# Softmax row sums in a fused transformer kernel: one product and ScalarE's logarithm and exponential in place of transposes, VectorE and GpSimd

**Profiler page.** How to read it: one execution, slowest core, us unless ns; L and a number is a source line. 1 busy time by engine, 2 the same in 40 slices (tenths; PEclk the granted TensorE clock), 3 DMA queues, 4 the chain that set the end, 5 groups by cost and what they waited for, 6 DMA issues and landing times. The chain is left out here.

```text
span 4178.0 us, 51797 instructions
## 1 busy us (share of the span) xinstructions
PE 3549.6 (85%) x17261; PEld 2100.9 (50%) x17261; DVE 3332.0 (80%) x3710; ACT 2515.8 (60%) x3575; POOL 2757.6 (66%) x2024
## 2 busy tenths in 40 slices
PE   5698888989999898989898898989999898989513
PEld 3363645646474655646473554647464554636201
DVE  4514788979898888979897897979888897979694
ACT  3345566767567576757666676657667676756431
POOL 0132766768686776768685776769586776769563
PEclk9698999999999999999999999999999999999756
DMA  4630201203030211203020211203030211203000
GB/s 170 249 104 16 86 31 51 71 16 107 1 107 16 82 41 51 71 16 107 6 102 17 72 50 40 82 6 117 1 106 16 71 51 35 87 6 102 0 5 5
DMA packets 69441, 247.83 MB, mean 59 GB/s; under 512 B 9600, under 2 KB 10112, under 8 KB 68736
## 3 DMA queue, kind: packets, MB, share of 16 engines
q1 hardware_dynamic: 66816, 235.28, 16.7%
q10 hardware_dynamic: 2304, 8.39, 0.5%
HBM read 212.19 MB, written 31.46 MB: 58 GB/s over the span
## 5 line engine op out<-in xcount | busy, mean ns | idle before, releaser
L680 POOL TENSOR_TENSOR kept<-kept,hb 128x512 f32<-128x512 f32 x640 | 811.4, 1301 | 67.9 <-DVE hb L1940 67.7
L1931 DVE TENSOR_TENSOR_SCAN hb<-ps,hb 128x512 f32<-128x512 f32 x640 | 745.0, 1205 | 17.5 <-ACT ps L1388 12.5
L942 PE MATMUL ps<-hid_bhi,wring 128*128 128x512 f32 x1536 | 629.3, 410 | 72.2 <-issue 55.7
L942 PE MATMUL ps<-hid_blo,wring 128*128 128x512 f32 x1536 | 621.5, 405 | 0.0
L1388 ACT ACTIVATE ps<-kept,a_neg 128x512 f32<-128x512 f32 x640 | 423.1, 691 | 174.4 <-DVE hb L1931 174.4
L942 PE MATMUL ps<-hid_ahi,wring 128*128 128x512 f32 x1280 | 517.1, 404 | 8.0 <-POOL hid_alo L695 8.0
L648 POOL TENSOR_TENSOR kept<-kept,hb 128x1024 f32<-128x1024 f32 x128 | 300.4, 2364 | 323.2 <-DVE hb L1875 297.9
L942 PE MATMUL ps<-hid_alo,wring 128*128 128x512 f32 x1280 | 504.8, 394 | 0.0
L2003 DVE TENSOR_REDUCE room<-ps 128x4 f32<-128x2048 f32 (+3 forms) x256 | 375.1, 1486 | 111.4 <-PE ps L1118 99.1
L633 POOL TENSOR_SCALAR_AFFINE_SELECT room<-room 128x512 f32<-128x512 f32 x256 | 221.3, 877 | 353.0 <-ACT room L1595 352.8
L1940 DVE TENSOR_TENSOR hb<-hb,ps 128x512 f32<-128x512 f32 x640 | 404.0, 673 | 0.2
(11 more groups left out here) (200 smaller groups left out, 7449.8 us busy)
## 6 DMA issues: line engine op xcount, KB each, us to landing
wring<-w_hi SPq DMA_DIRECT2D x352, 512.0 KB, 3.3
kept<-in_wffn SPq DMA_DIRECT2D x22, 512.0 KB, 6.2
w_hi<-wring SPq DMA_DIRECT2D x22, 512.0 KB, 6.9
w_lo<-wrest SPq DMA_DIRECT2D x22, 512.0 KB, 5.1
xn<-in_x_fm SPq DMA_DIRECT2D x17, 512.0 KB, 3.5
out_fm<-xc ACTq DMA_DIRECT2D x16, 512.0 KB, 5.3
room<-in_wmod SPq DMA_DIRECT2D x2, 1536.0 KB, 8.1
win<-in_win SPq DMA_DIRECT2D x1, 1024.0 KB, 8.4
```

What stands on the lines that cost most here:

```text
L680: pool.tensor_tensor(acc[:, m, :], acc[:, m, :], hb[:, s % 8, :], ALU.add).then_inc(acc_done, 1)
L942: mm = pe.matmul(bank(bk), wring[:, r % 3, at + k * P:at + (k + 1) * P], src[i][:, k, :], start=(k == 0 and i == 0), stop=(k == K - 1 and ...
L1931: dve.tensor_tensor_scan(hb[:, s % 8, :], bank(2 + m % 2), hb[:, s % 8, :], 0.0, ALU.mult, ALU.add).then_inc(scanned, 1)
```

**Timings so far.**

| | before |
|---|---|
| median of three runs | 4182.8 us (4182.35 to 4186.44) |
| the profiled execution | 4179.75 us, span 4178.0 us |
| TensorE busy | 3549.6 us (85%) |
| VectorE busy | 3332.0 us (80%) |
| GpSimd busy | 2757.6 us (66%) |
| ScalarE busy | 2515.8 us (60%) |
| granted TensorE clock, mean | 0.933 of full speed |

**Reference program.**

```python
dot = jnp.einsum('bqhs,bkhs->bhqk', q, k) * scalefactor
causal = jnp.triu(jnp.ones((t, t), dtype=bool), k=1)
dot = jnp.where(causal, -jnp.inf, dot)
attn = jax.nn.softmax(dot, axis=-1)
out = jnp.einsum('bhqk,bkhs->bqhs', attn, v).reshape(b, t, e)
return out @ Wu.T
```

**Change tried.** The selecting matrix becomes 128x128, so that one product leaves each head's sum on all 32 rows of that head. ScalarE takes the logarithm of the bank and writes the exponential of its negative back to the bank. The reciprocal, the repeating copy and the transposes are gone from VectorE, GpSimd and TensorE. `invert_sums` stands on ScalarE behind `exp_probs(1, 0)`, `exp_probs(2, 1)`, `exp_probs(3, 1)` and `copy_out(3)` for the four quads. The places of `row_sums` and `weigh` in their queues stay.

```diff
-        sum_sel = sb("sum_sel", [P, 4])
+        sum_sel = sb("sum_sel", [P, P])
...
-            def spread_sums(quad):
-                if att:
-                    pool.wait_ge(o_inverted, since(o_inverted, quad + 1))
-                    if quad >= 1:
-                        pool.wait_ge(o_turned, since(o_turned, quad))
-                    pool.tensor_copy(o_rep.rearrange("p t (g r) -> p (t g) r", r=32),
-                                     o_rec[:, :, None].to_broadcast([P, TT * 4, 32])).then_inc(o_spread, 1)
...
             def row_sums(quad):
                 if att:
                     pe.wait_ge(o_copied, since(o_copied, quad + 1))
-                    for i in range(TT):
-                        mm = pe.matmul(bank(4)[:, 4 * i:4 * i + 4], o_sb[:, quad, i * P:(i + 1) * P], sum_sel[:, :], start=True, stop=True)
-                    mm.then_inc(o_summed, 1)
-
-            def turn_sums(quad):
-                if att:
-                    pe.wait_ge(o_spread, since(o_spread, quad + 1))
-                    for i in range(TT):
-                        mm = pe.transpose(bank(4)[:, i * P:(i + 1) * P], o_rep[:, i, :], ident[:, :])
-                    mm.then_inc(o_turned, 1)
+                    pe.matmul(bank(4), sum_sel[:, :], o_sb[:, quad, :], start=True, stop=True).then_inc(o_summed, 1)
...
+            def invert_sums(quad):
+                if att:
+                    act.wait_ge(o_summed, since(o_summed, quad + 1))
+                    act.activation(o_log, bank(4), ACT.Ln).then_inc(o_logged, 1)
+                    act.wait_ge(o_logged, since(o_logged, quad + 1))
+                    act.activation(bank(4), o_log, ACT.Exp, scale=-1.0).then_inc(o_inverted, 1)
...
-            def invert(quad):
-                if att:
-                    dve.wait_ge(o_summed, since(o_summed, quad + 1))
-                    if quad >= 1:
-                        dve.wait_ge(o_spread, since(o_spread, quad))
-                    dve.reciprocal(o_rec, bank(4)[:, 0:TT * 4]).then_inc(o_inverted, 1)
-
             def weigh(quad):
                 if att:
-                    dve.wait_ge(o_turned, since(o_turned, quad + 1))
+                    dve.wait_ge(o_inverted, since(o_inverted, quad + 1))
                     dve.tensor_tensor(o_sb[:, quad, :], o_sb[:, quad, :], bank(4), ALU.mult).then_inc(o_normed, 1)
...
-    a["sum_sel"] = (part[:, 0:1] == 32 * np.arange(4)[None, :] + HS).astype(f)
+    a["sum_sel"] = (part == 32 * (col // 32) + HS).astype(f)
```

More of the change, by code:

```diff
@@ L145, in build @@
         next_log = part(REST + 16384, T)
-        o_rep = part(REST + 14336, TT, P)
-        o_rec = part(REST + 14336 + TT * P, TT * 4)
+        o_log = part(REST + 14336, T)
         PAIR = 2 * D // QB
@@ L182, in build @@
             sem(n) for n in ("s_done", "max_ready", "max_turned", "q_shifted", "st_done", "exp_done", "p_masked", "pv_done"))
-        o_copied, o_summed, o_inverted, o_spread, o_turned, o_normed, att_out, att_added = (
-            sem(n) for n in ("o_copied", "o_summed", "o_inverted", "o_spread", "o_turned", "o_normed", "att_out", "att_added"))
+        o_copied, o_summed, o_logged, o_inverted, o_normed, att_out, att_added = (
+            sem(n) for n in ("o_copied", "o_summed", "o_logged", "o_inverted", "o_normed", "att_out", "att_added"))
         w_loaded = [sem(f"w_loaded{i}") for i in range(3)]
@@ L500, in build @@
         each("att", 4, qk_done, qk_squared, qk_summed, qk_logged, qk_rstd_ready, qk_normed, ver_even, ver_odd, max_turned, q_shifted,
-             o_copied, o_summed, o_inverted, o_spread, o_turned, o_normed)
+             o_copied, o_summed, o_logged, o_inverted, o_normed)
         each("att", 3 * QUADS, s_done, max_ready, st_done, exp_done, pv_done)
@@ L752, in gpsimd_pass @@
             causal_probs(1, 0)
-            spread_sums(0)
             tail_add(3, 0)
@@ L764, in gpsimd_pass @@
             head_add(0, 0)
-            spread_sums(1)
             causal_probs(2, 1)
@@ L772, in gpsimd_pass @@
             causal_probs(3, 1)
-            spread_sums(2)
             quant_at(1, 3)
             causal_probs(3, 2)
-            spread_sums(3)
             quant_at(1, 12)
@@ L1238, in tensor_pass @@
             scores_turned(1, 1)
-            turn_sums(0)
             dt_proj(3)
@@ L1258, in tensor_pass @@
             scores(3, 2)
-            turn_sums(1)
             fin_turn(0)
@@ L1272, in tensor_pass @@
             head_spread(1, 1)
-            turn_sums(2)
             att_proj(0)
@@ L1279, in tensor_pass @@
             att_proj(1)
-            turn_sums(3)
             att_proj(2)
@@ L1699, in scalar_pass @@
             exp_probs(1, 0)
+            invert_sums(0)
             split(15, 16)
@@ L1724, in scalar_pass @@
             exp_probs(2, 1)
+            invert_sums(1)
             fin_affine()
@@ L1733, in scalar_pass @@
             exp_probs(3, 1)
+            invert_sums(2)
             fin_rows(1)
@@ L1736, in scalar_pass @@
             copy_out(3)
+            invert_sums(3)
             decay(2, 0)
@@ L2108, in vector_pass @@
             find_max(2, 0)
-            invert(0)
             split(12, 13)
@@ L2136, in vector_pass @@
             fin_scale()
-            invert(1)
             head_out(0, 1)
@@ L2143, in vector_pass @@
             quant_at(0, 4, 5, 6, 7, 8, 9, 10, 11)
-            invert(2)
             head_in(1, 0)
@@ L2148, in vector_pass @@
             quant_at(1, 4, 5, 6, 7, 8, 9, 10, 11)
-            invert(3)
             pick_next()
```

**Effect.** About level: a run takes 0.4% less time than it did.

| | before | changed |
|---|---|---|
| median of five runs | 4182.8 us | 4165.69 us (4160.0 to 4167.61) |
| ratio | | 0.996, 95% interval 0.9949 to 0.997 |
| span of the profiled execution | 4178.0 us | 4165.8 us |
| granted TensorE clock, mean | 0.933 | 0.932 |

The kernel became 0.4% faster, where 4128 us were forecast with a range of 4080 to 4170. The sign was right, 4165.69 lies inside the range, but the gain is 17 us instead of 55.

A forecast was written before the change was run, and what follows sets the result against it. The kernel was taken as bound mostly by TensorE, and in the attention stage by a relay between TensorE, ScalarE and VectorE. Shed products 65 plus waits 30 minus ScalarE 40 gave 55 us less, 4128 us, range 4080 to 4170.

The forecast's parts named there:

- The new product takes 0.59 us, so TensorE sheds 1.1 to 1.6 us per step, 70 to 100 us in all: Row-sum steps, attention stage, 64 per run: one 128x512 product replaces four small products (1.06 us) and four transposes (0.66 to 1.11).
- 65 us of it reach the path: Of TensorE's 70 to 100 us shed, 65 count; part only becomes waits for the maxima and exponentials.
- ScalarE's added time costs 40 us: Attention stage: logarithm and exponential add 1.29 us per step, 82.6 in all, ahead of later exponentials; about half reaches the path.
- The last relay takes 1.9 us where the old took 5: Last row-sum step of a pass, feeding the output projection: product, logarithm and exponential take 1.9 us against 5 before.
- The transposes made TensorE wait 87.1 us for GpSimd's copy, and 30 of it count: Row-sum steps: TensorE's 87.1 us of waits for the copy go, as VectorE alone awaits the new result; 30 us counted.
- The strongest way to the other side: ScalarE's 83 us delay exponentials and decays, TensorE's freed time becomes waiting, some 65 saved: about 4200 us; chance of slower 0.06.

**Why the prediction had the sign and missed the size.**

The change brought 17 us where 55 were forecast. The main cause, outright: the new row-sum product took 1.12 us and not 0.59, as much as the four small products that it replaced (1.06), so only the transposes were shed. TensorE's busy time fell by 25.7 us, where 70 to 100 were forecast to be shed, and its idle time rose by 13.5. ScalarE's added work cost about what was forecast, in part by bringing TensorE's clock down, which the forecast did not have. The sign held with little to spare: with the sizes put right, the forecast's own sum gives 4 to 22 us.

- **"The new product takes 0.59 us, so TensorE sheds 1.1 to 1.6 us per step, 70 to 100 us in all": this step failed.** 0.59 us is one of the two records of an fp32 product, seen alone at the edge of a window. The whole product took 1.12 us. What was shed is four transposes, 0.66 us at the full clock, 42 us for 64 steps. The forecast let 65 of some 85 us count; the same share of 42 is 32, and with the other terms as they stood the sum is 22 us, an estimate, against the measured 17. The Trainium skill, FP8 and Floating Point Precision, section TensorE Precision Notes, counts four passes through the array for a true fp32 product. An estimate by it, 4 x 512 columns at 2.4 GHz, is 0.85 us; the trace agrees, as two further products of 512 columns added 1.67 us, 0.83 each.
- **"65 us of it reach the path": failed in the first quad.** Between the shift of quad 0 and the copy of quad 1 a pass took 66.15 us before and 66.19 after. Neither side of the change shows there: with ScalarE's useless exponentials added to the old kernel it was 66.14. Other engines set that stretch, with little to spare: 1.67 us added to quad 0's product lengthened it by 0.95 us a pass, and the kernel by 12 to 16 us.
- **"ScalarE's added time costs 40 us": the right size, by a different way than was thought.** Two useless exponentials at the four places in the old kernel cost 37 us. The direct part is small: in the passes where the clock stayed full from quad 1 to quad 3, that stretch took 24.4 us in the changed kernel against 23.7 before. In nine of 13 passes it took 28.1 to 29.3 us, with TensorE at 1.2 GHz for 10 to 14 us in and right behind it.
- **TensorE's clock was not in the forecast at all.** The profile had it: the granted clock was 0.85 in the stretch of 1820 to 1840 us, where TensorE was busy 15.8 of 20 us. In each of the 14 passes with a last layer TensorE transposes the output of that layer's norm, once ScalarE has applied scale and shift (the affine step); this turning came to wait 1.51 us for ScalarE (at most 0.12 before), half for ScalarE's longer queue and half because the transposes no longer fill the time, and time at the lower clock there rose from 6.0 to 9.7 us a pass. With ScalarE's inversion of quad 1 behind the affine step the wait was 0.75 us, the low time 7.2, and the kernel took 4155.1 us. Two useless products per pass in the place of the wait brought 1.2 us and 4137.4. So a steady pass kept almost nothing of what was won (235.42 us against 235.63). It is not the largest part of the miss, though: in proportion to what the products gave back, the added low time is worth some 12 us (an estimate), partly within ScalarE's 37, and over the whole run low time rose only from 562 to 570 us, as it fell in the first two passes. The Trainium skill, TensorE: Matmul & The Clock Gate, section HAM oscillation — how this bites in real kernels, tells of a kernel in which a wait for a DMA in every turn of the loop, some 3 to 5 us, throttles the clock again each time. Here the clock is 1.00 ahead of the wait and 0.50 behind it, which agrees in kind, with a wait of 1.51 us and not all passes.
- **"The last relay takes 1.9 us where the old took 5": right in direction, from the wrong rows.** The 5 us (1833.85 to 1838.9) belong to the third quad, with other work of TensorE in between; the last quad's relay took 4.75 us in that pass (1844.57 to 1849.32). The new product and two activations take 2.4 us and not 1.9. From the last quad's copy to its weighing the mean went from 5.64 to 3.80 us, but at the full clock only from 5.45 to 4.92, because VectorE's scan now ends last there.
- **"The transposes made TensorE wait 87.1 us for GpSimd's copy, and 30 of it count": mis-sized.** The 87.1 us of the view add the waits of the matmuls and those of their weight loads, which run side by side. The view by the copy's line has them apart (us, times):

```profile
  PEld ps L1175: 53.2, 42
  PE ps L1175: 33.9, 31
```

  TensorE's matmuls waited 33.9 us. With the same share of that, 12 us, and the shed work at 32, the sum would be 4 us; with the shed work alone put right it is 22. The measured 17 lies between them. These waits went, and TensorE waited elsewhere: its idle time in all rose by 13.5 us. Only the second attention pass gained much, 7.6 us of the 12.2 between the profiled spans, and there the clock rose from 0.57 to 1.00 in the stretch of 407 to 415 us.
- **The strongest way to the other side** (about 4200 us, ScalarE's time coming in and TensorE's freed time turning into waits) had much of the mechanism and not the balance.

What stays open: why the clock holds in some passes of one kernel and falls in others, with the same instructions, and why it held in the second attention pass after the change. Missing transposes and ScalarE's work were told apart by the low time of one profiled execution each (6.0 us a pass with neither, 7.2 with the transposes missing and the affine step on time, 8.4 with ScalarE's work alone, 9.7 with both); a run with the transposes alone taken out was not made.

**What to carry to other kernels.**

Price a product by a whole one in the timeline, with its number of records, and not by a record at the edge of a window. Read a sum of waits per engine: matmuls and weight loads that wait for the same thing are counted side by side. Where the granted clock already dips in a stage, look at the wait that comes ahead of each dip, and at what the change does to it from both sides: the work that filled the time, and the queue that is waited for. Work moved to an engine with idle time still stands in its queue: see which instruction comes next in it and who waits for that one.

**What the runs showed of the hardware that was not expected.**

- More work made the kernel faster. Two useless products, 1.94 us together, in each of 14 passes, 27 us of work, brought the time from 4165.7 to 4137.4 us. TensorE's busy time went down with them, from 3523.9 to this:

```profile
PE 3509.0 (85%) x16677; PEld 2030.6 (49%) x16677; DVE 3326.6 (80%) x3646; ACT 2582.8 (62%) x3703; POOL 2719.7 (66%) x1960
```

- An fp32 product with 512 columns costs the same as four fp32 products with 4 columns: 1.12 and 1.06 us.
- GpSimd's copy of 128x512 took 0.61 us in 49 of 64 cases and 2.55 to 2.62 us in the last quad of the other 15 passes. In the pass shown it began at 1845.99 beside a scan of VectorE (1845.91, 2.29 us). TensorE waited 1.22 us for it ahead of the transposes. With the copy gone the slow place passed to the instruction that now starts beside the scan, a multiplication of the quantisation: 1.04 us before, 3.04 now. Both rows, before and then changed:

```profile
1848.58 1.04 POOL L287 TENSOR_TENSOR room<-room,q_sc 128x512 f32<-128x512 f32 x1
1835.28 3.04 POOL L286 TENSOR_TENSOR room<-room,q_sc 128x512 f32<-128x512 f32 x1 [5.18 <-DVE room L284]
```
